# Two weight pieces in each of an expert's first four slots, first weights turned inside the routing stage

## What was changed

The slots of an expert become four at least. In each of the first four slots two pieces of the next expert's weights are prepared (a "granule", loaded by four transfers into a buffer of two pieces instead of four). The bound on slots grows from 42 to 66, and the slot tables with it from 48 to 72 columns. Seven of the first expert's pieces are turned behind routing tiles 20 to 29, the eighth after the last tile. The scatter index is taken by `tensor_scalar` with `beyond` as its scalar instead of `tensor_tensor`; the bias comes in four parts; ScalarE's `exp_sum` stands behind the weights' high parts.

```diff
+    GRAN = 4
+    PG = K // GRAN
-    SLOTS = -(-((N + E * (P - 1)) // P + 1) // TURN) * TURN
+    SLOTS = -(-(max(GRAN * (E - 1) + N // P, N // P + E) + 1) // TURN) * TURN
...
-        w_raw = sb("w_raw", [P, WR, NB, QW])
+        w_raw = sb("w_raw", [P, PG, NB, QW])
...
+        def piece_at(t):
+
+            m = (t - FIRST_PIECE) * 3 // 4
+            fresh = t >= FIRST_PIECE and m < K - 1 and (t - 1 < FIRST_PIECE or (t - 1 - FIRST_PIECE) * 3 // 4 != m)
+            return m if fresh else None
...
+            def first_piece(m):
+
+                if m == 0:
+                    dve.wait_ge(sj_ready, NG)
+                    dve.wait_ge(si_ready, NG)
+                else:
+                    cut_low(0, (m - 1) // PG, (m - 1) % PG, 0, cut_a)
+                    dve.wait_ge(w_ready, m)
+                turn_weights(0, m // PG, m % PG, cut_a)
...
+                if (m := piece_at(t)) is not None:
+                    first_piece(m)
...
-                nc.vector.tensor_tensor(scatter_row[:, s:s + 1], rows[:, s, TOK:TOK + 1].bitcast(I32),
-                                        beyond[:, bass.ds(t, 1)], ALU.max)
+                nc.vector.tensor_scalar(scatter_row[:, s:s + 1], rows[:, s, TOK:TOK + 1].bitcast(I32),
+                                        beyond[:, bass.ds(t, 1)], None, ALU.max)
...
-            link(nc.vector.tensor_scalar(n_slots[:, :], n_slots_i[:, :], 1.0, None, ALU.max))
+            link(nc.vector.tensor_scalar(n_slots[:, :], n_slots_i[:, :], float(GRAN), None, ALU.max))
...
+                    with dve.If(work > 0):
                         dve.wait_ge(xt_ready, t + 2)
                         turn_rows(t + 2, TURN // 2 * i + (r + 2) // 2, r % 2, cut_a)
...
+                        with dve.If(work > 1):
+                            e = dve.value_load(slot_tab[0:1, 1, bass.ds(t, 1)], min_val=0, max_val=E - 2)
+                            j = dve.value_load(slot_tab[0:1, 3, bass.ds(t, 1)], min_val=0, max_val=GRAN - 1)
+                            par = dve.snap((e + 1) % 2)
+                            turn_weights(e + 1, j, 0, cut_b)
+                            xt_low(t + 2, home, cut_a)
+                            dve.wait_ge(xt_ready, t + 3)
+                            turn_weights(e + 1, j, 1, cut_a)
+                            cut_low(e + 1, j, 0, par, cut_b)
+                            cut_low(e + 1, j, 1, par, cut_a)
+                            settled(w_ready, K * e + K + PG * j + PG)
                         with dve.Else():
-                            first_pieces(rows_cut)
+                            xt_low(t + 2, home, cut_a)
                         finish(t, r)
```

More of the change, by code:

```diff
@@ L40, in build @@
     LEAD = 6
+    FIRST_PIECE = 20
     Q, NB, QW = 4, 4, H // 4
@@ L50, in build @@
     NOBODY = 2 * N
-    WR = 4
     x_t = x.rearrange("b (p c) h -> b c p h", c=TB)
@@ L142, in build, with by_slot @@
         lower_f, ones = th[:, RTH - 1, 0:P], th[:, RTH - 2, 0:P]
-        after_start, start_by_slot = [ctx_tr[:, :, :, :].rearrange("p c d n -> p (c d n)")[:, TAB * E * j:TAB * E * (j + 1)]
-                                      .rearrange("p (s e) -> p s e", e=E) for j in range(2)]
-        end_by_slot = sj[:, 0, :, :].rearrange("p n c -> p (n c)")[:, 0:TAB * E].rearrange("p (s e) -> p s e", e=E)
+        def by_slot(tile):
+            return tile[:, 0:TAB * E].rearrange("p (s e) -> p s e", e=E)
+        after_start = by_slot(ctx_tr[:, :, :, :].rearrange("p c d n -> p (c d n)"))
+        end_by_slot, start_by_slot = [by_slot(sj[:, j, :, :].rearrange("p n c -> p (n c)")) for j in range(2)]
+        spare = [sj[:, j, :, :].rearrange("p n c -> p (n c)")[:, TAB * E:] for j in range(2)]
+        n_begun, newest, nth, base, not_last = [spare[0][:, TAB * j:TAB * (j + 1)] for j in range(5)]
+        used, kinds, granule, with_load = [spare[1][:, TAB * j:TAB * (j + 1)] for j in range(4)]
         wt = sb("wt", [P, 2, 2, K, H], F32R)
@@ L172, in build @@
         row_stored = [sem(f"row_stored{s}") for s in range(RX)]
-        w_landed = [sem(f"w_landed{s}") for s in range(WR)]
+        w_landed = sem("w_landed")
         xb_landed = [sem(f"xb_landed{s}") for s in range(2)]
@@ L275, in _, with settled @@
         def _(sp):
+            def settled(done, value):
+                sp.wait_ge(done, value)
+                sp.sem_inc(sp_passed, 1)
             for g in range(2):
@@ L293, in _, with load_granule, load_first @@
             sp.dma_start(bias_bc[:, 0, :], bias[0:1, :].to_broadcast([P, H])).then_inc(bias_landed, 16)
-            def load_piece(e, m):
+            W_rows = W.rearrange("e o h -> (e o) h")
+            def load_granule(row0):
                 for q in (0, 2, 1, 3):
-                    sp.dma_start(w_raw[32 * q:32 * (q + 1), m % WR, :, :],
-                                 in_blocks(W[bass.ds(e, 1), P * m:P * (m + 1), :].rearrange("a o h -> (a o) h"),
-                                           q)).then_inc(w_landed[m % WR], 16)
+                    sp.dma_start(w_raw[32 * q:32 * (q + 1), :, :, :].rearrange("p m b c -> p (m b) c"),
+                                 in_blocks(W_rows[row0, :], q, PG * NB)).then_inc(w_landed, 16)
+            def load_first(g):
+                if g:
+                    sp.wait_ge(w_turned, PG * g)
+                load_granule(slice(P * PG * g, P * PG * (g + 1)))
+            load_first(0)
             for g in range(4, NG):
@@ L306, in _ @@
                 sp.dma_start(xr[:, slot_of(t), 0:H], tile_of(x_t, t)).then_inc(x_landed[slot_of(t)], 16)
[L307 to L311, removed]
+            for g in range(1, GRAN + 1):
+                load_first(g)
             for s in range(RX):
@@ L331, in _ @@
                     t = TURN * i + r
-                    work = sp.value_load(slot_tab[0:1, 0, bass.ds(t, 1)], min_val=0, max_val=4)
+                    work = sp.value_load(slot_tab[0:1, 0, bass.ds(t, 1)], min_val=0, max_val=3)
                     with sp.If(work > 0):
-                        sp.wait_ge(xb_turned, t + 2)
+                        settled(xb_turned, t + 2)
                         load_blocks(sp, row_of(t + 3), r + 3)
[L336 to L353, removed]
@@ new lines, in _ @@
+                        with sp.If(work > 1):
+                            e = sp.value_load(slot_tab[0:1, 1, bass.ds(t, 1)], min_val=0, max_val=E - 2)
+                            j = sp.value_load(slot_tab[0:1, 3, bass.ds(t, 1)], min_val=0, max_val=GRAN - 1)
+                            settled(w_hi_ready, K * e + K + PG * j + 1)
+                            sp.dma_start(bias_bc[:, bass.ds((e + 1) % 2, 1), bass.ds(j * (P * PG), P * PG)]
+                                         .rearrange("p a h -> p (a h)"),
+                                         bias[bass.ds(e + 1, 1), bass.ds(j * (P * PG), P * PG)].to_broadcast([P, P * PG])
+                                         ).then_inc(bias_landed, 16)
+                            with sp.If(work > 2):
+                                o = sp.value_load(slot_tab[0:1, 4, bass.ds(t, 1)], min_val=0, max_val=E * H - P * PG)
+                                settled(w_turned, K * e + K + PG * j + PG)
+                                load_granule(bass.ds(o, P * PG))
@@ L358, in _ @@
                             sp.nop()
[L359 to L369, removed]
+                        if r == 0:
+                            with sp.If(i > 0):
+                                settled(out_stored[RING - 1], 32 * i)
                             with sp.Else():
                                 sp.nop()
[L372 to L375, removed]
+                        else:
+                            settled(out_stored[(r - 1) % RING], 32 * i + 16 * ((r - 1) // RING + 1))
+                        load_rows(sp, row_of(t + 2), r + 2)
                     with sp.Else():
@@ L495, in _ @@
                     t = TURN * i + r
-                    work = pool.value_load(slot_tab[0:1, 0, bass.ds(t, 1)], min_val=0, max_val=4)
+                    work = pool.value_load(slot_tab[0:1, 0, bass.ds(t, 1)], min_val=0, max_val=3)
                     with pool.If(work > 0):
@@ L571, in logits_copy, with cut_high @@
                 nc.scalar.activation(lgt, lgt_ps, ACT.Copy).then_inc(lgt_copied, 1)
+            def cut_high(e, j, n, par, ps):
+                act.wait_ge(w_turned, K * e + PG * j + n + 1)
+                nc.scalar.activation(
+                    wt[:, bass.ds(par, 1), 0, :, bass.ds(j * (P * PG) + P * n, P)].rearrange("p a k o -> p (a k) o"),
+                    ps[:, :].rearrange("p (k o) -> p k o", k=K), ACT.Copy).then_inc(w_hi_ready, 1)
             for g in range(2):
@@ L618, in scaled_bias @@
                                      ACT.Identity, bias=scal[:, k, 3:4], scale=scal[:, k, 6:7]).then_inc(rb_ready, 1)
[L620 to L623, removed]
+            cut_high(0, GRAN - 1, PG - 1, 0, cut_a)
             xt_high(0, 0, cut_b)
-            cut_high(0, 6, 0, cut_a)
-            cut_high(0, 7, 0, pair[1])
```

(115 more changed lines are left out.)

38 lines of the change are left out of this document (7 added, 31 removed).

## The program it belongs to

```python
# x (4,1024,1024), ctx (4,1024,256), E = 8 experts, W (8,1024,1024), b (8,1024)
xn = layernorm(x)
xij = sigmoid((ctx @ w_i)[:, :, None] + (ctx @ w_j)[:, None, :] + b0)
x = x + tanh(g_xattn) * (0.6 * xij + 0.4 * xn)
xt = layernorm(x).reshape(-1, 1024)              # 4096 tokens
probs = softmax(xt @ wg); idx = argmax(probs); gate = probs[idx]
out = gate * (W[idx] @ xt + b[idx])              # one expert for each token
x = x + tanh(g_ffn) * out
```

## Baseline

| what | us |
|---|---|
| median of the runs | 681.76 |
| the profiled execution's own time | 681.23 |
| span of its trace | 679.6 |
| TensorE / VectorE / ScalarE / GpSimd busy | 565.8 / 446.4 / 274.2 / 334.2 |
| last matmul of the routing stage ends, first matmul of the experts starts | 180.75, 201.48 |
| last row of the table stored | 192.61 |
| scatter index (L801), slot that turns four pieces / slot that turns none | 2.25 / 0.15 |
| last `finish` starts, last scatter issued | 661.59, 663.78 |

### Its profile

The page is one execution under the profiler, slowest core; times in us unless marked ns, Lnnn a source line. Parts: engine busy times, 40 slices in busy tenths (PEclk is TensorE's granted clock), DMA queues, the critical chain, the costliest instruction groups (busy, mean ns, idle before and its releaser), DMA issues.

```text
span 679.6 us, 14019 instructions
## 1 busy us (share of the span) xinstructions
PE 565.8 (83%) x2841; PEld 453.0 (67%) x2842; DVE 446.4 (66%) x557; ACT 274.2 (40%) x408; POOL 334.2 (49%) x489
## 2 busy tenths in 40 slices
PE   7798888988319969979779996996998899699990
PEld 5576666766218758868558884884886787488870
DVE  3477786887799866845873786686488457843420
ACT  2676667675334323423332333333333233332220
POOL 1576787688403354336336335434642364256540
PEclk8799998999759969989789997997999899899995
DMA  7912766593888875855775687576667547445530
GB/s 265 413 44 88 268 230 220 182 281 135 289 281 233 224 215 179 231 182 189 241 214 164 179 237 203 193 211 213 209 191 209 170 159 204 140 157 179 169 127 13
DMA packets 83667, 134.72 MB, mean 198 GB/s; under 512 B 11569, under 2 KB 64305, under 8 KB 83505
## 3 DMA queue, kind: packets, MB, share of 16 engines
q1 hardware_dynamic: 73712, 99.47, 49.3%
q0 software_dynamic: 9792, 33.82, 13.1%
HBM read 99.44 MB, written 35.91 MB: 199 GB/s over the span
## 4 chain that ended last, share of the span: by engine, by line
PE 28%; DVE 23%; issue 18%; ACT 8%; DMA 6%; POOL 5%; DVEq 4%; SPq 2%; ACTq 2%; POOLq 2%
PE pair L1058 15%; DVE wt L782 8%; ACT wt L598 4%; PE pair L985 4%; DVE pair L777 4%; DVE xr L718 4%; PE pair L996 4%; DVE rows L804 2%; PE pair L969 2%; DMA out_x<-rows,scatter_row 2%; ACT rb L617 2%; PE pair L974 1%; DVE xc_tr L725 1%; DMA rows<-table 1%; DMA ctx_in<-in_ctx 1%
## 5 line engine op out<-in xcount | busy, mean ns | idle before, releaser
L1058 PE MATMUL pair<-wt,xt 128*128 x1728 | 416.1, 404 | 64.6 <-DVE rows L804 43.7
L1058 PEld LDWEIGHTS pair<-wt,xt 128*128 128x128 f32 x1728 | 336.7, 195 | 143.7 <-issue 68.9
L488 POOL TENSOR_TENSOR rows<-rows,rb 128x1024 f32<-128x1024 f32 x37 | 88.6, 2396 | 164.4 <-ACT rb L617 162.8
L782 DVE TENSOR_TENSOR wt<-pair,wt 128x1024 f32 (+1 forms) x64 | 77.6, 1212 | 30.5 <-ACT wt L598 30.5
L598 ACT ACTIVATE wt<-pair 128x1024 f32 (+1 forms) x64 | 64.3, 1025 | 78.0 <-DVE pair L777 72.2
L604 ACT ACTIVATE xt<-pair 128x1024 fp32r<-128x1024 f32 x38 | 39.0, 1026 | 136.3 <-DVE pair L790 136.2
L777 DVE STREAM_TRANSPOSE pair<-w_raw 128x1024 f32<-128x1024 f32 x64 | 79.7, 1250 | 1.9
L790 DVE STREAM_TRANSPOSE pair<-xb 128x1024 f32<-128x1024 f32 x38 | 47.7, 1255 | 47.4 <-issue 25.8
L804 DVE SCALAR_TENSOR_TENSOR rows<-pair,scal,rows 128x1024 f32<-128x1024 f32 x36 | 46.0, 1278 | 44.8 <-PE pair L1058 44.4
L617 ACT ACTIVATE rb<-bias_bc,scal 128x1024 f32 (+1 forms) x37 | 46.0, 1244 | 48.5 <-POOL scal L485 41.2
L794 DVE TENSOR_TENSOR xt<-pair,xt 128x1024 fp32r<-128x1024 f32 x38 | 46.4, 1222 | 28.3 <-ACT xt L604 28.3
(11 more groups left out here) (123 smaller groups left out, 411.0 us busy)
## 6 DMA issues: line engine op xcount, KB each, us to landing
w_raw<-in_L_ffn_W SPq DMA_DIRECT2D x256, 128.0 KB, 2.9
xb<-table SPq DMA_DIRECT2D x156, 128.0 KB, 2.6
rows<-table SPq DMA_DIRECT2D x38, 520.0 KB, 3.7
xr<-in_x SPq DMA_DIRECT2D x32, 512.0 KB, 7.1
ctx_in<-in_ctx SPq DMA_DIRECT2D x8, 512.0 KB, 5.1
bias_bc<-in_L_ffn_b SPq DMA_DIRECT2D x8, 512.0 KB, 5.3
out_x<-rows,scatter_row POOLq DMA_INDIRECT x36, 4.2
table<-xr,pos POOLq DMA_INDIRECT x32, 4.6
```

The source lines that it names most:

```text
L488: nc.gpsimd.tensor_tensor(rows[:, k, 0:H], rows[:, k, 0:H], rb[:, :], ALU.add).then_inc(base_ready, 1)
L782: nc.vector.tensor_tensor(where[:, :, 1].rearrange("p a k o -> p (a k) o"), ps[:, :].rearrange("p (k o) -> p k o", k=K), where[:, :, 0].re ...
L1058: last = nc.tensor.matmul(out_ps[r % 2][:, HALF * h:HALF * (h + 1)], xt[:, r % RING, x_part, k, :], wt[:, bass.ds(par, 1), w_part, k, HALF ...
```

## Measured

Run time went up by 3.7%.

The changed kernel takes 709.59 us (median of 10 runs, 702.35 to 713.63), beside 683.7 us for the kernel before on the same chip: a ratio of 1.0368 with a 95% interval of 1.0306 to 1.0430, slower. The profiled execution took 711.45 us and has a span of 709.4 us.

What follows compares the result with a forecast made beforehand. VectorE was taken to set the expert loop's pace, with TensorE's pace next. Loop -42, routing +14, gap -3, slot table +1 and skips +41 sum to +11, or 691 us allowing a little for overlap; range 664 to 712.

Steps and rivals of the forecast that it cites:

- The scatter index: Expert loop, slots with weights: VectorE loses the 2.25 us wait of the scatter index, part of 10 to 12 us.
- The expert loop: Between first and last finish: 11.3 us a slot, near TensorE's pace; 437.7 falls to about 396, 42 us saved.
- the larger slot table: Before the expert loop: the larger slot table adds 1 us.
- the term for the skips: End of the kernel: 30 slots skipped, not 6; 24 more at 1.7 us each cost 41 us.
- the routing term: Routing tiles 20 to 29: seven turns and six subtractions of 1.23 us, 16 us, of which 14 counted as added.
- The gap behind the routing stage: Gap before the loop: waits for the table's stores and row blocks, so moving weights out gives back only about 3 us.
- the single weight buffer: Expert loop: the single w_raw pair, reload then next turn, may hold the loop a little above TensorE's pace.

## Review

### Why the prediction was right, and which of its terms were not

The kernel got slower because two costs outweighed a real gain. The larger bound on slots makes every engine skip 30 unused slots at the end instead of 6, and the 24 more cost 31 to 32 us: with the loop cut to 42 slots and nothing else changed the kernel took 679.2 us beside 684.0 of the kernel before, where the whole change took 709.6 beside 683.7. Turning the first weights inside the routing stage lengthened tiles 20 to 31 from 42.4 to 69.6 us, 27 us, and gave nothing back. The expert loop gained 37 us, from 460.1 to 423.1. With the spread over four slots, a weight buffer of four pieces as before, 42 slots and the first weights where they had been, the kernel took 655.3 us, 0.958 of the kernel before.

The prediction's sum was +11 us; the two traces differ by 29.8. The loop gave 37.0 us and not 42, tiles 20 to 31 of the routing stage took 27.5 more and not 14, the gap behind it grew by 1.4 and did not shrink by 2 (3 less for the weights, 1 more for the larger slot table), the end 30.8 and not 41, and 7.1 us before tile 20 were in no term. So the kernel got slower for the reasons that the prediction gave, but that the time stayed inside its range, near the upper end, was in part luck: the term for the skips was 10 us too high and covered much of what the routing term lacked.

1. The direction, and the end of the kernel. The prediction (691 us, between 664 and 712) charged the new bound on slots with 41 us, 24 skips at 1.7 us. The term, its place and nearly its price were right; what it missed is that the engines skip side by side, so that only the slowest one counts, and only once it ends last. SyncE is the slowest, with 1.6 us a skip against 0.8 to 1.0 on the other four. With 30 skips it is through at 709.2 us, and the others by 697.4; with 6 skips it is through 9.8 us after the last finish, but GpSimd's `DRAIN`, 5.6 us long and the last record of its work, makes the end 16.4 us long. So 24 skips took SyncE 38.7 us, and 32.4 of them show. SyncE, the queue that loads, differs from the others by pauses behind its branches: one of 1.4 to 1.6 us in each turn of six skips and one of 2.3 to 2.4 us between two turns. Once the last scatter has landed nothing but instructions is moved: from 660 to 710 us the instruction queue shows 25 packets of 8 KB, five to each turn of six, in the kernel with 42 slots 5 from 652 to 669. The Trainium skill, page "Runtime: NRT & Kernel Launch", section "Instruction fetch mechanics", says that a taken branch to code outside the loaded pages has to wait for a fetch. The trace agrees as far as pauses and packets keep step. With a branch more in each slot of SyncE and VectorE their skips took 1.9 and 1.7 us, and the queue showed over 50 packets; a shorter code was not tried.

2. The routing stage. This is the term that was mis-sized: 14 us for thirteen operations of 1.23 us; it measured 27.3 (69.64 against 42.37 in the traces of the 42-slot kernel and the kernel before). VectorE did only 13.1 us more work in the stretch (48.50 against 35.37 busy). Another 6.9 us were waits for a weight buffer of a single granule: a granule could be loaded only when both pieces of the one before had been turned, and a tile later it was needed; with four pieces of buffer the stretch took 62.8 us. The rest shows in TensorE: the same 307 matmuls kept it busy for 47.4 us at a mean granted clock of 0.78 of full speed, before for 35.8 at 1.00. Behind its longer waits for VectorE it ran at the lower of its two levels: eight transposes behind a pause of 6.1 us took 1.97 us, elsewhere 1.09. TensorE and VectorE take turns in this stage, so work added to one slowed the other; how much of the 27.3 us the lower clock makes up was not tried by itself. With the eight pieces put back behind the stage it took 42.3 us again, at a clock of 1.00.

3. The gap behind the routing stage. The prediction said that the table's stores set it and that emptying it gives back 3 us. The first half is right: the last stores landed 24.0 us after tile 31's add, before 23.4. The 3 us did not come: with all sixteen weight operations in the gap it lasted 32.3 us in the kernel before and 33.7 where they were put back, with thirteen of them moved out 33.7 in the changed kernel and 31.4 to 32.2 in four of its variants. VectorE had the time for them there at next to no cost; the change paid for work that had been all but free.

4. The expert loop. The prediction took 42 us off between first and last finish, at 11.3 us a slot. It was 29.2 there (437.7 to 408.5, 11.67 a slot) and another 7.8 between the first matmul and the first finish, which the sum did not count. That TensorE's pace is the floor was right. At the 10.99 us of the last slots 36 slots would take 395.6 us. In the kernel before TensorE was busy for 416.1 and waited 44.0 us, now it is busy for 407.9 and waits 15.2; the busy time above 395.6 goes with the granted clock, 0.94 on average before and 0.97 now. The 15.2 us are five waits for VectorE, of 6.1, 4.1, 3.4, 0.9 and 0.7 us. The longest comes from the single weight buffer, as the prediction feared: VectorE had waited 7.5 us for a load. But of the 72.7 us that VectorE waits for weights most hide behind TensorE's work, and with a buffer of four pieces, where they are gone, the loop took 429.8 us: TensorE then waited 21 us, in other places. That kernel also has a branch more in each slot, and the two were not tried apart. Nor was the spread tried apart from the new order of the scatter index (point 5), which every kernel with this gain shares.

5. The scatter index. The prediction counted on saving the 2.25 us that the index took in slots with weights; the change had given it a new form. The wait went, but the form did nothing for it: with the index read from two tensors again the operation took 0.16 us in all 36 slots and the ratio was 1.0359 instead of 1.0368. What removed the wait is the order: the index now comes about 1.3 us ahead of GpSimd's add of 2.4 us instead of beside it. The Trainium skill, page "SBUF — State Buffer", section "SBUF: two separate sides", says that a VectorE operation with two SBUF inputs and a GpSimd operation that reads SBUF exclude each other for a whole instruction. The trace before agrees, with an index of 2.42 us started 0.01 us after an add of 2.41.

### What to carry to other kernels

A static bound on a loop whose length the data decide costs time for every unused slot, here 1.6 us each on the engine that skips slowest, at the very end where nothing hides it once that engine ends last: count the slots that the new bound adds before the balance inside the loop, and look which engine is through last. Before work is moved out of a gap, look at what ends the gap; if it is a chain of stores and loads, the work there is free, and in a stage where two engines take turns it costs more than its own duration. A wait that disappears along with a new instruction may have gone with the new order: put the old instruction back into the new order to see.

### What the runs showed that was not expected

VectorE's waits for weights in the loop (72.7 us) and the four slots of 15.6 to 17.2 us look like the loop's limit and are not: it stayed at 422 to 430 us when either was removed, since TensorE was busy nearly all the time and what it waits came elsewhere. And a skipped slot is not a fixed price: with one more branch on two engines in each slot, 24 skips more cost 41.4 us (57.8 against 16.4) and not 32.4.

The 7.1 us that the first trace of the changed kernel had lost before tile 20 are not in every execution: between 30 and 45 us its TensorE ran at a granted clock of 0.63, in the 42-slot kernel, which is the same program there, at 1.00, and there the loss was 1.0 us. That trace is of the fastest execution of the 42-slot kernel (670.7 us, median 679.2), so how often the loss occurs is not known. In the first trace the first weight load stood among the loads of the context, as in all kernels with the early load; three of the five traces with it showed the low clock and a late tile 20, none of the three without it. Whether the load is the cause was not tried by itself, and the chip is a rival: of the four variants with the early load the two run on one chip were not late, the two run on another were, and none of the variants without it was traced on that second one.
